# Two transfers for the gather table, and 16-bit one-hot compares on paired slots, in an attention and expert kernel

## The diff under test

The token part of the table is written from `xna` (now 256 wide) as soon as the block is normalized, and the eight weights from a tile of their own (`wgt`) by a second transfer with its own semaphore. The one-hot tables, the number rows and the slot numbers are all 16-bit, each slot number is stored twice side by side, and the compare runs over pairs; `oh_lo` is made in two instructions of 2048 elements a block, at two places, where there were four of 1024 at three.

```diff
-        xna = sb1("xna", [P, TT, AUG])
+        xna = sb1("xna", [P, TT, D])
+        wgt = sb1("wgt", [P, TT, NE])
-        slot_lo = sb1("slot_lo", [P, TT, NE])
-        slot_hi = sb1("slot_hi", [P, TT, NE])
+        slot_lo = sb1("slot_lo", [P, TT * NE, 2], BF16)
+        slot_hi = sb1("slot_hi", [P, TT * NE, 2], BF16)
-        oh_hi = sb1("oh_hi", [P, TT * NE, NT // P])
+        oh_hi = sb1("oh_hi", [P, TT * NE, NT // P], BF16)
...
+            def tokens_out(s):
+                sp.dma_start(table_blk[s][:, :, 0:D], xna[:, :, :]).then_inc(table_in, DMA)
+
             sp.wait_ge(xn_ok, 1)
+            tokens_out(0)
             sp.dma_start(xa[:, :, :], x_blk[1]).then_inc(x_in, DMA)
...
                 sp.wait_ge(w_ok, s + 1)
-                sp.dma_start(table_blk[s], xna[:, :, :]).then_inc(table_in, DMA)
+                sp.dma_start(table_blk[s][:, :, D:AUG], wgt[:, :, :]).then_inc(wtab_in, DMA)
                 if not first:
                     sp.wait_ge(y_ok, 2 * s + 2)
                     sp.dma_start(out_blk[s - 1], yout[:, :, :]).then_inc(yout_free, DMA)
+                if not last:
+                    sp.wait_ge(xn_ok, s + 2)
+                    tokens_out(s + 1)
                 if more:
-                    sp.wait_ge(xn_ok, s + 2)
                     sp.dma_start(xa[:, :, :], x_blk[s + 2]).then_inc(x_in, DMA)
...
                     if not first:
-                        dve.wait_ge(table_in, DMA * s)
-                    v.tensor_tensor(xna[:, :, D:AUG], pr[:, :, :], keep[:, :, :], ALU.mult).then_inc(w_ok, 1)
+                        dve.wait_ge(wtab_in, DMA * s)
+                    v.tensor_tensor(wgt[:, :, :], pr[:, :, :], keep[:, :, :], ALU.mult).then_inc(w_ok, 1)
...
-                chain.link(v.tensor_copy(slot_lo[:, :, :], lo_i[:, :, :]))
-                chain.link(v.tensor_tensor(slot_hi[:, :, :], slot[:, :, :], slot_lo[:, :, :], ALU.subtract))
-                n = TT * NE
-                hi = slot_hi[:, :, :].rearrange("p t e -> p (t e)")
-                v.tensor_tensor(oh_hi[:, :, :], hi_iota[:, :].unsqueeze(1).to_broadcast([P, n, NT // P]),
-                                hi.unsqueeze(2).to_broadcast([P, n, NT // P]), ALU.is_equal).then_inc(slot_ok, 1)
+                twice = lambda a: a[:, :, :].rearrange("p t e -> p (t e)").unsqueeze(2).to_broadcast([P, TT * NE, 2])
+                chain.link(v.tensor_copy(slot_lo[:, :, :], twice(lo_i)))
+                chain.link(v.tensor_tensor(slot_hi[:, :, :], twice(slot), slot_lo[:, :, :], ALU.subtract))
+                one_hot_rows(oh_hi, hi_iota, slot_hi, slice(0, TT * NE)).then_inc(slot_ok, 1)
...
-            def one_hot(s, t):
-
-                ins = v.tensor_tensor(oh_lo[:, t * NE:(t + 1) * NE, :], lo_iota[:, :].unsqueeze(1).to_broadcast([P, NE, P]),
-                                      slot_lo[:, t, :].unsqueeze(2).to_broadcast([P, NE, P]), ALU.is_equal)
-                if t == TT - 1:
+            def one_hot_rows(table, numbers, slots2, rows):
+
+                n, m = rows.stop - rows.start, numbers.shape[1] // 2
+                return v.tensor_tensor(
+                    table[:, rows, :].rearrange("p n (m two) -> p n m two", two=2),
+                    numbers[:, :].rearrange("p (m two) -> p m two", two=2).unsqueeze(1).to_broadcast([P, n, m, 2]),
+                    slots2[:, rows, :].unsqueeze(2).to_broadcast([P, n, m, 2]), ALU.is_equal)
+
+            def one_hot(s, part):
+
+                n = TT * NE // 2
+                ins = one_hot_rows(oh_lo, lo_iota, slot_lo, slice(part * n, part * n + n))
+                if part == 1:
                     ins.then_inc(lo_ok, 1)
...
                 if not first:
-                    one_hot(s - 1, 2)
-                    one_hot(s - 1, 3)
+                    one_hot(s - 1, 1)
                     head_norm(s - 1, 1, chain)
...
                 if not last:
                     queries(s + 1, 0)
-                one_hot(s, 1)
```

More of the change, by code:

```diff
@@ L117, in build @@
         ones_bf = sb("ones_bf", [P, P], BF16)
-        lo_iota = sb("lo_iota", [P, P])
-        hi_iota = sb("hi_iota", [P, NT // P])
+        lo_iota = sb("lo_iota", [P, P], BF16)
+        hi_iota = sb("hi_iota", [P, NT // P], BF16)
         part = sb("part", [P, 1])
@@ L238, in build @@
                  "s_ps s_ok pv_ps sq_ok ms_ps ro_ok var_ok rs0_ok ln_x_ok ln_o_ok on_ok onhi_ok onlo_ok wo_ps xr_in yout_free y_ok "
-                 "ls_ok ex_ok sel_ok rank_ps rank_ok slot_ok lo_ok oh_ok idx_ps idx_ok w_ok table_in "
+                 "ls_ok ex_ok sel_ok rank_ps rank_ok slot_ok lo_ok oh_ok idx_ps idx_ok w_ok table_in wtab_in "
                  "dve_step pool_step tab_ok w_in wsplit "
@@ L246, in build @@
          s_ps, s_ok, pv_ps, sq_ok, ms_ps, ro_ok, var_ok, rs0_ok, ln_x_ok, ln_o_ok, on_ok, onhi_ok, onlo_ok, wo_ps, xr_in, yout_free, y_ok,
-         ls_ok, ex_ok, sel_ok, rank_ps, rank_ok, slot_ok, lo_ok, oh_ok, idx_ps, idx_ok, w_ok, table_in,
+         ls_ok, ex_ok, sel_ok, rank_ps, rank_ok, slot_ok, lo_ok, oh_ok, idx_ps, idx_ok, w_ok, table_in, wtab_in,
          dve_step, pool_step, tab_ok, w_in, wsplit,
@@ L273, in _, with first_half @@
             sp.dma_start(w_raw[:, :], wffn[0]).then_inc(w_in, DMA)
+            def tokens_out(s):
+                sp.dma_start(table_blk[s][:, :, 0:D], xna[:, :, :]).then_inc(table_in, DMA)
             sp.wait_ge(xn_ok, 1)
+            tokens_out(0)
             sp.dma_start(xa[:, :, :], x_blk[1]).then_inc(x_in, DMA)
-            def first_half(s, first, more):
+            def first_half(s, first, more, last=False):
                 if not first:
@@ L298, in _ @@
             first_half(NBLK - 2, False, False)
-            first_half(NBLK - 1, False, False)
+            first_half(NBLK - 1, False, False, True)
             sp.wait_ge(y_ok, 2 * NBLK)
@@ L419, in _ @@
             pool.wait_ge(table_in, DMA * NBLK)
+            pool.wait_ge(wtab_in, DMA * NBLK)
             done = pool.alloc_register("tiles_done")
@@ L551, in norm_apply @@
                 for t in range(TT):
-                    last = a.activation(xna[:, t, 0:D], xa[:, t, :], ACT.Identity, bias=nmr_x[:, t:t + 1],
+                    last = a.activation(xna[:, t, :], xa[:, t, :], ACT.Identity, bias=nmr_x[:, t:t + 1],
                                         scale=rstd_x[:, t:t + 1])
@@ L966, in _ @@
             second_half(NBLK - 1, True, chain)
-            one_hot(NBLK - 1, 2)
-            one_hot(NBLK - 1, 3)
+            one_hot(NBLK - 1, 1)
             add_indices(NBLK - 1)
@@ L974, in _ @@
             dve.wait_ge(table_in, DMA * NBLK)
+            dve.wait_ge(wtab_in, DMA * NBLK)
             chain.link(v.scalar_tensor_tensor(idx_f[:, :, :], idx_acc[:, :, 1, :], float(P), idx_acc[:, :, 0, :],
```

## The computation

```python
xn = layernorm(x)                      # 4096 tokens of 256 numbers (16 sequences of 256)
# attention, 16 heads of 16, chunks of 64, linear (no softmax)
q = (q @ fq1.T + b1) * (q @ fq2.T + b2);  k = the same with fk1, fk2
o = causal sum of (q k^T) v;  o = o * rsqrt(mean(o*o) + eps) * norm_w;  attn = o @ wo.T
# experts: 8, hidden 512, top-p routing
probs = softmax(xn @ router_w.T);  w = probs where kept (cumulative share up to 0.9), else 0
ffn = sum over e of (silu(xn @ gate[e].T) * (xn @ up[e].T)) @ down[e].T * w[:, e]
out = x + attn + ffn
```

## Baseline

| | |
|---|---|
| median of 3 runs | 932.98 us (921.2 to 935.61) |
| profiled execution | 928.07 us, span 926.4 us |
| TensorE busy (PE) | 794.3 us, 86% of the span |
| VectorE busy (DVE) | 555.0 us, 60% |
| ScalarE busy (ACT) | 368.4 us, 40% |
| GpSimd busy (POOL) | 383.2 us, 41% |
| low one-hot compares, 128x1024, 32 times | 46.7 us, 1482 ns each |
| high one-hot compares, 128x1024, 8 times | 9.8 us, 1225 ns each |

### One profiled run, no edit

The page is one execution under the profiler, slowest core; times in us unless marked ns, Lnnn a source line. Parts: engine busy times, 40 slices in busy tenths (PEclk is TensorE's granted clock), DMA queues, the critical chain, the costliest instruction groups (busy, mean ns, idle before and its releaser), DMA issues.

```text
span 926.4 us, 19957 instructions
## 1 busy us (share of the span) xinstructions
PE 794.3 (86%) x6592; PEld 706.1 (76%) x6593; DVE 555.0 (60%) x1157; ACT 368.4 (40%) x818; POOL 383.2 (41%) x381
## 2 busy tenths in 40 slices
PE   5889898898989898669898998888988989888993
PEld 5667666676767676459897888888987889888993
DVE  4658686777777767626456556465456555565442
ACT  3234434434434343324343344443444343443441
POOL 2000000000001014437666567576667666676663
PEclk9879898989989898679999999999999999999997
DMA  3110201111120202413432423334324324333332
GB/s 112 57 63 9 85 28 63 46 45 58 33 89 3 69 1 76 97 47 52 121 51 46 120 46 88 84 51 120 58 46 114 57 46 114 52 52 57 58 57 34
DMA packets 38417, 57.97 MB, mean 63 GB/s; under 512 B 4096, under 2 KB 33792, under 8 KB 37376
## 3 DMA queue, kind: packets, MB, share of 16 engines
q0 software_dynamic: 19776, 27.16, 17.9%
q1 hardware_dynamic: 18624, 30.59, 9.4%
HBM read 35.58 MB, written 22.15 MB: 62 GB/s over the span
## 4 chain that ended last, share of the span: by engine, by line
PE 35%; issue 19%; DVE 18%; DMA 11%; ACT 10%; POOL 3%; ACTq 1%; POOLq 1%; DVEq 1%; SPq 0%
DMA out<-ybuf,s_idx 7%; PE A L1033 6%; PE A L1035 6%; PE A L1034 6%; DVE h L1014 4%; DVE h_lo L1016 3%; ACT h_hi L705 3%; PE S L1073 3%; DMA xg<-gather_table,g_idx 2%; PE O L1033 2%; DMA gather_table<-xna 2%; PE O L1035 2%; PE O L1034 2%; PE O L1100 2%; ACT sg L703 1%
## 5 line engine op out<-in xcount | busy, mean ns | idle before, releaser
L366 POOL DMA_INDIRECT out<-ybuf,s_idx x104 | 173.7, 1670 | 60.0 <-issue 37.8
L1033 PE MATMUL A<-gT_hi,w_hi 128*128 128x256 f32 x588 | 169.1, 288 | 5.5 <-issue 4.0
L1016 DVE TENSOR_TENSOR h_lo<-h,h_hi 128x256 fp32r<-128x256 f32 x196 | 114.1, 582 | 94.8 <-ACT h_hi L705 78.8
L1034 PE MATMUL A<-gT_lo,w_hi 128*128 128x256 f32 x588 | 167.5, 285 | 0.0
L1035 PE MATMUL A<-gT_hi,w_lo 128*128 128x256 f32 x588 | 167.1, 284 | 0.0
L354 POOL TENSOR_TENSOR on_lo<-on,on_hi 128x512 fp32r<-128x512 f32 x16 | 20.9, 1305 | 330.8 <-ACT on_hi L522 330.8
L1033 PE MATMUL O<-w_hi,h_hi 128*128 128x256 f32 x392 | 118.0, 301 | 21.8 <-DVE h_lo L1016 21.8
L705 ACT ACTIVATE h_hi<-h 128x256 fp32r<-128x256 f32 x196 | 81.9, 418 | 113.1 <-DVE h L1014 101.0
L437 POOL DMA_INDIRECT xg<-gather_table,g_idx x100 | 100.7, 1007 | 62.4 <-POOL g_idx L435 43.4
L1033 PEld LDWEIGHTS A<-gT_hi,w_hi 128*128 128x128 f32 x588 | 114.3, 194 | 7.5 <-issue 7.3
L1034 PEld LDWEIGHTS A<-gT_lo,w_hi 128*128 128x128 f32 x588 | 113.9, 194 | 0.0
(11 more groups left out here) (181 smaller groups left out, 1666.7 us busy)
## 6 DMA issues: line engine op xcount, KB each, us to landing
w_raw<-wffn SPq DMA_DIRECT2D x8, 1536.0 KB
gather_table<-xna SPq DMA_DIRECT2D x8, 528.0 KB
xa<-x SPq DMA_DIRECT2D x8, 512.0 KB, 3.4
xr<-x SPq DMA_DIRECT2D x8, 512.0 KB, 4.7
out<-yout SPq DMA_DIRECT2D x8, 512.0 KB, 2.9
out<-ybuf,s_idx POOLq DMA_INDIRECT x104
xg<-gather_table,g_idx POOLq DMA_INDIRECT x100
w_raw<-wqk_nat SPq DMA_DIRECT2D x1, 512.0 KB, 5.4
```

The source lines that it names most:

```text
L366: pool.indirect_dma_start(out=out, out_offset=bass.IndirectOffsetOnAxis(ap=s_idx[:, sub:sub + 1], axis=0), in_=ybuf[:, sub, :], in_offset= ...
L1016: v.tensor_tensor(h_lo[:, ic, :], h[:, ic, :], h_hi[:, ic, :].bitcast(F32), ALU.subtract).then_inc(hlo_ok, 1)
L1033: mm(out_ap, l_hi, r_hi, start=(k == 0), stop=False)
L1034: mm(out_ap, l_hi, r_lo, start=False, stop=False)
```

## Timing with the edit

New time over old: 0.9544, so faster.

| | before | after |
|---|---|---|
| median of 10 runs each | 929.42 us | 890.13 us |
| lowest and highest | 921.20, 935.61 us | 881.87, 898.16 us |
| ratio after to before, 95% interval | | 0.9544 (0.9500 to 0.9588) |
| span of the profiled execution | 926.4 us | 889.0 us |
| one block of stage one, in its steady part | 44.3 us | 39.1 us |

The kernel is 4.6% faster; the ratio is taken over the fast runs alone, as a kernel has a second, slower state in some of its executions. The last three rows put all of the gain in stage one: the first gather starts 38.9 us earlier, and what follows is about as long as before. Of the 38.9 us, 25.9 lie in the five steady blocks between the third and the eighth normalization (from 94.34 to 315.80 us before, from 83.86 to 279.43 us after), 10.5 ahead of them and 2.6 behind them.

A forecast was written before the change was run, and what follows sets the result against it. The token stage was taken as bound by a chain through all engines, held up by the late token transfer. Savings of (3.6 + 0.6 + 1.1) us in seven blocks, 37 us less 2 us for other waits, took 933 to 898 us, range 887 to 911.

The forecast's parts named there:

- The wait of ScalarE and TensorE: Token stage, each block: ScalarE idles 7.47 us until the token transfer lands, TensorE 3.36 us for the key copy; early sending frees both.
- The clock behind the wait: TensorE after its key-copy wait: about 4.8 us a block at half clock, which full clock would do in 2.4 us.
- the discount: Early transfer's gain counted as 3.6 us a block, below the 5.8 us bound, because VectorE's score, index-sum and slot steps run serially.
- The compares: One-hot tables: 16-bit pairs at twice the rate save 0.6 us (high) and 1.1 us (low) a block.
- The way to slower: Compares gain nothing, delaying score masks; small weight pieces hold up queued transfers beyond 3 us freed: 940 us; over 2% slower 0.01.

## Review

### Why the prediction was right

**The main cause.** The early transfer of the tokens makes most of the gain. With it alone the kernel took 900.4 us against 928.0 us before (ratio 0.9692); with the whole change 890.1 us (0.9544); with everything but the early transfer 928.1 us (0.9948). The transfer went out only when the routing weights were ready, out of the tile that the next block's tokens are written to; ScalarE waited for it in every block, TensorE waited for ScalarE, and TensorE's next work ran at half clock. The forecast was 898 us in a range of 887 to 911, from a gain of 35 us; measured are 39 us (929.4 to 890.1). Of the 8 us between forecast and result, 4 are this larger gain and the rest is the starting point, 933 us from three runs where ten gave 929.4.

**The wait of ScalarE and TensorE** on the transfer was named as what bounds the block: 7.47 us of ScalarE and 3.36 us of TensorE, because one tile held both the tokens on their way out and the next block's. Both waits vanished in the profile after, and came back, at 6.81 and 2.90 us, when the tokens alone were sent late again. The step held.

**The clock behind the wait.** The prediction took about 4.8 us at half clock as 2.4 us that full clock would save. With the wait of 3.36 us that made 5.8 us a block as a bound, of which it counted 3.6, since VectorE's steps then come one after another. With the early transfer alone the five steady blocks (between two normalizations in the middle of the first stage) took 3.4 us less each on average: 40.2 us instead of 44.3, or 41.8 where a half clock still fell on the projections. The whole first stage gained 28.6 us where 25 were counted. The parts are these. With the wait kept and TensorE kept busy through it by extra matmuls, the half clock was gone from four of five steady blocks, and such a block took 43.0 us: full clock gave back 1.3 us, not 2.4, because TensorE then worked only 2.89 of 4 us while VectorE was busy for 3.86. The wait itself was worth 2.8 us (43.0 to 40.2) of its 3.36. So the reason given for the discount, VectorE's row of steps, held. That 3.6 was nearly met is partly luck: a block at full clock gained 4.1 us, and a new half clock of 1.6 us in two of five, which the prediction didn't foresee, brought the average down. The Trainium skill ("TensorE: Matmul & The Clock Gate", section "HAM oscillation — how this bites in real kernels") tells of a loop in which a wait for data slows the clock anew in every round; the trace of the kernel before agrees (0.50 behind 3.36 us of waiting, in every steady block).

**The compares.** Counted were 0.6 us for the high table and 1.1 us for the low one in each block, 12 us in all, if pairs of 16-bit numbers are compared at twice the rate. The rate is as estimated: a compare of 2048 numbers takes 1.215 us, one of 1024 takes 0.69 us where it took 1.22. Read once instead of in pairs, the same 16-bit slots take 2.28 us, and the kernel 903.1 us. On top of the early transfer the compares brought 10.3 us in stage one. Between blocks at full clock that is only 1.1 us a block (40.2 to 39.1), less than the 1.7 counted, since the chain ahead of the head norm now goes through TensorE and ScalarE and no longer through the low compare. The rest comes from the clock: with the compares shorter no steady block in the profile has the half-clock stretch that cost 1.6 us in two of five. Both together are 1.8 us a steady block, so the count of 1.7 was met partly by luck: the share of the clock was not in it. The Trainium skill ("VectorE: DVE Perf Modes", section "Mode 2×_1P — pack two bf16 into one 32-bit read") asks for 16-bit numbers with a step of one; the run with a step of zero agrees, 2.28 us against 1.215.

**The two gains depend on each other through the clock.** In the five steady blocks the compares alone gain 1.9 us, and behind the early transfer 8.8 us. In the kernel with the tokens sent late a block stays 44.2 us long in most cases, as the half clock then falls on 6.9 us of work instead of 4.8; its one steady block at full clock takes 41.8 us, 1.3 less than the 43.0 us of the kernel before with its clock held up, so at full clock the compares are worth about the same with or without the wait, as far as one block shows. The whole time shows 0.5% for the compares alone (ratio 0.9948) and 10 us behind the early transfer. That the prediction added the two gains came out right only because both parts were made together.

**The way to slower** (compares that gain nothing, and small pieces of the weights' transfer that hold up others in the queue; 940 us) didn't come about. With compares of 2.28 us that gained nothing the kernel still took 903.1 us. The weights' 16 KB land in 1.8 us, and the loads of `xa` and `xr`, though they now take 5.9 and 6.2 us where they took 3.4 and 4.7, are waited for by nobody in a steady block.

**What stays open.** From the first gather on, the profiled executions took 529 to 532 us for the kernels before, after and with the early transfer alone, 535 us for the one that reads the slot numbers once, but 540 and 538 us for the one with late tokens and the one with the extra matmuls, at a lower granted clock in the first 33 us (0.76 against 0.82; over 33 us that is about 2 us of work at full clock, an estimate, and too little for 8 to 10 us). Why their gains in stage one of 9.3 and 6.4 us are not in the whole time was not settled; one profiled execution of each can't tell a cause from chance. Nor is it known why the half clock follows some thin places or waits and not others: it followed a stretch with 2.77 us of work in 4 and not one with 2.72 in the same kernel, and five of the six waits of 2.8 to 2.9 us in the kernel with late tokens.

### What to carry to other kernels

When one tile holds both what is leaving and what the next round writes, look at which part of it is ready first: give the late, small part a tile and a transfer of its own, and send the large part at once. Judge a wait of TensorE by the granted clock of the stretch behind it as well, but don't count all that full clock would save: here 1.3 us of 2.4 came back, because VectorE's steps were next in line. For a compare against a repeated 16-bit value, store the value twice side by side and let the innermost step run over the pair; 16-bit alone changed nothing.

### What was not expected of the hardware

In the kernel before, one low compare in each block took 2.28 us where the same instruction took 1.22 elsewhere. It started 0.11 us after an instruction of GpSimd:

```profile
201.73 1.30 POOL L354 TENSOR_TENSOR on_lo<-on,on_hi 128x512 fp32r<-128x512 f32 x1 [35.27 <-ACT on_hi L522]
...
201.84 2.28 DVE L834 TENSOR_TENSOR oh_lo<-lo_iota,slot_lo 128x1024 bf16<-128x1024 f32 x1
```

The extra 1.06 us is near what was left of GpSimd's instruction when the compare started (1.19 us), as if the compare had to let it end first. The Trainium skill ("SBUF — State Buffer", section "Who interferes with whom") says that a VectorE instruction with two inputs in SBUF and a GpSimd instruction that reads SBUF block each other, and that the first one to start goes first; this row agrees. No run moved either of the two alone, so the cause is argued and not shown. In the kernel after no low compare stands at that place and all take 1.215 to 1.224 us. It cost nothing before either, since VectorE waited 0.24 us for ScalarE right behind it.
